# A two-phase block kernel: the second phase's preparation moved into the first phase's drain, the tail in halves, steps written out

## What was changed

The tiles that hold the second phase's weights, its first block and the staging of both get the place of the first phase's weights and token tiles (a class `Shared` lays both sets over one allocation). In the drain, turn 64, the first phase's DMA queue loads them once the last projections have been taken; turns 64 to 67 do the splits, the residual, the norm, the transposes and the token split of block 0 on VectorE, ScalarE, GpSimd and TensorE. The second phase starts with semaphores set as if it had done this itself, and the wait for the last store of `o` moves from the end of the first phase into the second phase's DMA queue. The first phase's steps are all written out. The last block's tail is done in two halves, and its GpSimd passes become VectorE passes. The down product waits for the gated ternary result half by half.

```diff
+class Shared:
+    def __init__(self, ctx, nc):
+        n_w, n_h, n_t = KH * WT * P, IPB * KH * T, NC * HID
...
+        ctx.enter_context(nc.sbuf_tensor("both", [P, 2 * n_w + 2 * n_h + 2 * n_t], F32))
+        self.at = 0
+        self.w_hi, self.w_lo = (self.take(n, [KH, WT * P], F32R) for n in ("w_hi", "w_lo"))
+        self.h_hi, self.h_lo = (self.take(n, [IPB, KH, T], F32R) for n in ("h_hi", "h_lo"))
+        self.hs, self.xt = (self.take(n, [NC, HID], F32) for n in ("hs", "xt"))
+        self.at = 0
+        self.wu_hi, self.wu_lo = (self.take(n, [KH, 2 * INTER], F32R) for n in ("wu_hi", "wu_lo"))
+        self.wd_hi, self.wd_lo = (self.take(n, [INTER_TILES, HID], F32R) for n in ("wd_hi", "wd_lo"))
+        self.wu_st = self.take("wu_st", [4, KH, T], F32)
...
 mamba_phase
         def run(eng, slot):
-            for j in range(HEAD):
+            for j in range(NSTEP + HEAD):
                 slot(0, j)
-            with eng.Fori(0, BATCH - 1) as b:
-                for j in range(HEAD, HEAD + SPB):
-                    slot(b, j)
-            for j in range(HEAD, TAIL):
-                slot(BATCH - 1, j)
...
 SyncE
+            def load_next_phase():
+                sp.wait_ge(s["z_taken"], 2 * NSTEP)
+                sp.wait_ge(s["dat_ready"], NI)
+                sp.wait_ge(s["h_stored"], 16 * NI)
+                sp.wait_ge(s["dt_done"], NI)
+                for n, dram in enumerate((o_dram, h_dram)):
+                    sp.dma_start(x1[:, n, :, :], dram[0:T, :].rearrange("(c p) n -> p c n", p=P)).then_inc(s["x1_loaded"], 16)
+                for m, n in enumerate(UP_ORDER):
+                    sp.dma_start(wu_st[:, m, :, :], ...).then_inc(s[f"wu_loaded{m}"], 16)
+                sp.dma_start(wd_st[:, :, :], w_dn.rearrange("(k p) n -> p k n", p=P)).then_inc(s["wd_loaded"], 16)
...
+                if k == NSTEP:
+                    load_next_phase()
...
-            sp.wait_ge(s["o_stored"], 16 * (NI + 1))
...
 GpSimd
+                if k == NSTEP:
+                    pool.wait_ge(s["ms2_done"], 1)
+                    pool.wait_ge(s["hs_done"], 4 * NI)
+                    pool.tensor_tensor(r1[:, :], ms[:, :], neg_half[:, :], ALU.pow).then_inc(s["r2_done"], 1)
...
 ScalarE
+                if k == NSTEP:
+                    next_squares()
+                    head_up(0)
+                if k == NSTEP + 1:
+                    next_scale()
+                    head_up(1)
+                if k == NSTEP + 2:
+                    head_up(2)
+                    head_up(3)
+                    act.wait_ge(s["wd_loaded"], 16)
+                    act.activation(wd_hi[:, :, :], wd_st[:, :, :], ACT.Copy).then_inc(s["wd_head"], 1)
...
 VectorE
+                if k == NSTEP:
+                    dve.wait_ge(s["x1_loaded"], 32)
+                    dve.tensor_tensor(x1[:, 0, :, :], x1[:, 0, :, :], x1[:, 1, :, :], ALU.add).then_inc(s["x1_done"], 1)
+                    dve.wait_ge(s["ssq2_done"], 4)
+                    dve.wait_ge(s["r1_done"], NI)
+                    dve.tensor_scalar(ms[:, :], ssq[:, :], 1.0 / HID, EPS, ALU.mult, ALU.add).then_inc(s["ms2_done"], 1)
+                if k == NSTEP + 1:
+                    rest_up(0)
+                    rest_up(1)
+                if k == NSTEP + 2:
+                    for kk in range(KH):
+                        dve.wait_ge(s["xt2_ready"], kk + 1)
+                        dve.tensor_copy(t_hi[:, kk, :], pj[kk][:, :]).then_inc(s["t_head"], 1)
+                        dve.wait_ge(s["t_head"], kk + 1)
+                        dve.tensor_tensor(t_lo[:, kk, :], pj[kk][:, :], t_hi[:, kk, :].bitcast(F32), ALU.subtract
+                                          ).then_inc(s["t_ready"], 1)
+                    rest_up(2)
+                    rest_up(3)
+                if k == NSTEP + 3:
+                    dve.wait_ge(s["wd_head"], 1)
+                    dve.tensor_tensor(wd_lo[:, :, :], wd_st[:, :, :], wd_hi[:, :, :].bitcast(F32), ALU.subtract
+                                      ).then_inc(s["wd_ready"], 1)
...
 TensorE
+                if k == NSTEP + 2:
+                    pe.wait_ge(s["x1r_done"], 4)
+                    for kk in range(KH):
+                        for c in range(NC):
+                            last = pe.transpose(pj[kk][:, c * CH:(c + 1) * CH], x1r[:, c, kk * P:(kk + 1) * P], ident[:, :])
+                        last.then_inc(s["xt2_ready"], 1)
...
 mlp_phase, SyncE
+            sp.wait_ge(both.o_stored, 16 * (NI + 1))
             run(sp, slot)
...
 mlp_phase, VectorE, last block
+                if known(i) and i == NI:
+                    p = (j - 1) % 2
+                    last_half(i, p, 0)
+                    last_norm(i, p, 0)
+                    last_half(i, p, 1)
+                    last_ternary(i, 0)
+                    last_norm(i, p, 1)
+                    last_ternary(i, 1)
+                    last_out(i, p, 0)
+                    last_out(i, p, 1)
+                    return
...
 mlp_phase, TensorE
                 if new:
                     pe.wait_ge(s["rest_done"], KI * (i + 1))
-                    if j:
-                        pe.wait_ge(s["f_done"], 2 * i)
                     for n in range(2):
...
+                        if j:
+                            wait_apart(pe, s["f_done"], 2 * (i - 1) + n + 1)
+                        down(i, n)
```

More of the change, by code:

```diff
@@ L1 @@
+import math
 from contextlib import ExitStack
@@ L50, in wait_apart, with take @@
     eng.wait_ge(sem, value)
+INTER_TILES = INTER // P
+UP_ORDER = (0, 2, 1, 3)
+class Shared:
+    def __init__(self, ctx, nc):
+        n_w, n_h, n_t = KH * WT * P, IPB * KH * T, NC * HID
+        self.nc = nc
+        self.ln2_c = ctx.enter_context(nc.sbuf_tensor("ln2_c", [P, KH], F32))
+        self.o_stored = ctx.enter_context(nc.semaphore("o_stored"))
+        self.base = -(-nc.sbuf_base // 32) * 32
+        ctx.enter_context(nc.sbuf_tensor("both", [P, 2 * n_w + 2 * n_h + 2 * n_t], F32))
[7 more added lines that the diff above has]
+        self.wu_st = self.take("wu_st", [4, KH, T], F32)
+        self.x1 = self.take("x1", [2, NC, HID], F32)
+        self.wd_st = self.take("wd_st", [INTER_TILES, HID], F32)
+        self.t_hi, self.t_lo = (self.take(n, [KH, T], F32R) for n in ("t_hi", "t_lo"))
+        self.x1r = self.take("x1r", [NC, HID], F32)
+    def take(self, name, shape, dt):
+        part = self.nc.alloc_sbuf_tensor_at(name, [P] + shape, dt, offset=self.base + 4 * self.at)
+        self.at += math.prod(shape)
+        return part
 def mamba_phase(nc, x, w_in, ln1, conv_w, conv_b, a_log, d_par, dt_bias, w_out, mnorm, c_t, w_mod,
-                h_dram, o_dram, mod_dram, a_dram, p_dram):
+                h_dram, o_dram, mod_dram, a_dram, p_dram, both, w_up, w_dn, ln2):
     ctx = ExitStack()
@@ L69, in mamba_phase @@
         zero = sb("zero", [HEADS, CH])
-        w_hi = sb("w_hi", [P, KH, WT * P], F32R)
-        w_lo = sb("w_lo", [P, KH, WT * P], F32R)
+        w_hi, w_lo, h_hi, h_lo, hs, xt = both.w_hi, both.w_lo, both.h_hi, both.h_lo, both.hs, both.xt
+        wu_hi, wu_lo, wd_hi, wd_lo, wu_st, wd_st = both.wu_hi, both.wu_lo, both.wd_hi, both.wd_lo, both.wu_st, both.wd_st
+        t_hi, t_lo, x1, x1r, ln2_c = both.t_hi, both.t_lo, both.x1, both.x1r, both.ln2_c
         w_o = sb("w_o", [P, YT, HID])
@@ L152, in mamba_phase @@
             "ds_ready chain_link chain_done y_ready skip_done gate_done sq_done acc_done "
-            "o_ready o_taken q_ready oms_done ry_done o_scaled o_stored").split()}
+            "o_ready o_taken q_ready oms_done ry_done o_scaled "
+            "ln2_loaded x1_loaded wu_loaded0 wu_loaded1 wu_loaded2 wu_loaded3 wd_loaded x1_done ssq2_done ms2_done r2_done "
+            "x1r_done xt2_ready t_head t_ready wu_head wu_ready wd_head wd_ready").split()}
+        s["o_stored"] = both.o_stored
         w_loaded = [sem(f"w_loaded{n}") for n in range(len(stages))]
@@ L500, in _, with head_up, next_squares, next_scale @@
             decay_exp(0)
+            def head_up(m):
+                n = UP_ORDER[m]
+                act.wait_ge(s[f"wu_loaded{m}"], 16)
+                for kk in range(KH):
+                    act.activation(wu_hi[:, kk, n * T:(n + 1) * T], wu_st[:, m, kk, :], ACT.Copy,
+                                   scale=ln2_c[:, kk:kk + 1]).then_inc(s["wu_head"], 1)
+            def next_squares():
+                act.wait_ge(s["ln2_loaded"], 16)
+                act.wait_ge(s["x1_done"], 1)
+                act.wait_ge(s["r1_done"], NI)
+                for c in range(NC):
+                    act.activation(x1r[:, c, :], x1[:, 0, c, :], ACT.Square, accum_out=ssq[:, c:c + 1]
+                                   ).then_inc(s["ssq2_done"], 1)
+            def next_scale():
+                act.wait_ge(s["r2_done"], 1)
+                act.wait_ge(s["ssq2_done"], 4)
+                for c in range(NC):
+                    act.activation(x1r[:, c, :], x1[:, 0, c, :], ACT.Copy, scale=r1[:, c:c + 1]).then_inc(s["x1r_done"], 1)
```

(154 more changed lines are left out.)

36 lines of the change are left out of this document (9 added, 27 removed).

## What the kernel has to compute

```python
def _L0_attn_ref(x, ...):                       # x: 4 x 1024 x 256, float32
    h = mamba2(rmsnorm(x, ln1_w), ...)          # 32 heads of 64, state 64, conv of 4 taps
    x = x + h
    hh = rmsnorm(x, ln2_w) @ mlp_in_w.T         # 256 -> 2048
    gate, up = (hh[..., :INTER], hh[..., INTER:])
    h2 = jax.nn.silu(gate) * up @ mlp_out_w.T   # 1024 -> 256
    return x + h2
...
mod = (_silu(L0_c) @ L0_wmod).reshape(L0_c.shape[0], 6, 1, -1)
sa, ca, ga, sb, cb, gb = (mod[:, 0], ..., mod[:, 5])
h = _layernorm(x, axis=-1) * (1 + ca) + sa
x = x + ga * _L0_attn_ref(h, ...)
h = _layernorm(x, axis=-1) * (1 + cb) + sb
x = x + gb * _L0_ffn_ref(h, ...)                # ternary x and ternary weights, 256 -> 256
return x
```

## Where the time went without the edit

| | |
|---|---|
| time, median of 3 runs | 1535.76 us (1534.26 to 1536.95) |
| the profiled execution's own time | 1537.21 us |
| its span in the profile | 1535.4 us |
| TensorE (PE) busy | 1395.4 us, 91% |
| VectorE (DVE) busy | 1197.0 us, 78% |
| ScalarE (ACT) busy | 817.7 us, 53% |
| GpSimd (POOL) busy | 944.1 us, 61% |

### One profiled run, no edit

One profiled execution on the slowest core, in us unless ns is written; L12 is line 12 of the kernel. 1 busy time (PEld: TensorE's weight loads), 2 busy tenths in 40 slices (PEclk: granted clock), 3 DMA queues, 4 the chain that ended last, 5 costly groups with the idle time before them and its releaser, 6 DMA issues. The chain is left out here.

```text
span 1535.4 us, 30806 instructions
## 1 busy us (share of the span) xinstructions
PE 1395.4 (91%) x10240; PEld 1124.9 (73%) x10240; DVE 1197.0 (78%) x2382; ACT 817.7 (53%) x2063; POOL 944.1 (61%) x699
## 2 busy tenths in 40 slices
PE   5689999999999999999999999999993899999994
PEld 3477777777777777777777777877772788888884
DVE  6888899889879989988998899898881655555552
ACT  5566656655655666566556556666653433333320
POOL 0278669758866876787688578768774033322222
PEclk7799999999999999999999999999997899999997
DMA  6533324323433342243334232433323211111110
GB/s 189 173 102 114 104 87 138 98 91 96 127 90 104 97 138 87 94 133 104 90 103 132 73 114 84 128 100 97 111 83 107 92 33 52 61 55 61 55 35 28
DMA packets 83068, 148.10 MB, mean 96 GB/s; under 512 B 9432, under 2 KB 47064, under 8 KB 82912
## 3 DMA queue, kind: packets, MB, share of 16 engines
q1 hardware_dynamic: 82912, 146.17, 30.6%
HBM read 131.44 MB, written 13.66 MB: 95 GB/s over the span
## 5 line engine op out<-in xcount | busy, mean ns | idle before, releaser
L380 POOL TENSOR_TENSOR dec<-dec,g_s 128x512 f32<-128x512 f32 x256 | 322.4, 1280 | 278.6 <-DVE w_end L784 184.3
L543 ACT ACTIVATE xw<-xdt,w_end 128x64 f32<-128x64 f32 x1024 | 257.7, 336 | 155.9 <-DVE w_end L784 151.3
L781 DVE TENSOR_TENSOR_SCAN dec<-a_bc,inj 128x512 f32<-128x512 f32 x256 | 297.3, 1202 | 19.0 <-issue 6.9
L689 DVE SCALAR_TENSOR_TENSOR xc<-pj,cw,xc 128x509 f32<-128x509 f32 (+2 forms) x384 | 261.9, 736 | 0.0
L917 PE MATMUL pj<-h_hi,w_hi 128*128 128x512 f32 x512 | 225.4, 440 | 17.6 <-DVE xc L689 17.6
L1061 PE MATMUL oa<-w_o,yb 128*128 128x256 f32 x1024 | 232.7, 380 | 0.0
L1061 PEld LDWEIGHTS oa<-w_o,yb 128*128 128x128 f32 x1024 | 192.6, 190 | 27.3 <-issue 0.2
L917 PE MATMUL pj<-h_hi,w_lo 128*128 128x512 f32 x512 | 206.5, 403 | 0.0
L917 PE MATMUL pj<-h_lo,w_hi 128*128 128x512 f32 x512 | 206.1, 403 | 0.0
L395 POOL TENSOR_TENSOR yb<-yb,xc 128x512 f32<-128x512 f32 x128 | 163.5, 1277 | 5.4 <-DVE xc L791 5.4
L405 POOL TENSOR_TENSOR acc<-acc,sq 128x512 f32<-128x512 f32 x120 | 155.0, 1291 | 11.4 <-POOL acc L405 8.0
(11 more groups left out here) (198 smaller groups left out, 2663.6 us busy)
## 6 DMA issues: line engine op xcount, KB each, us to landing
a_bc<-decay_scratch SPq DMA_DIRECT2D x128, 512.0 KB, 3.7
p_bc<-product_scratch SPq DMA_DIRECT2D x128, 256.0 KB, 4.0
dec<-w_in SPq DMA_DIRECT2D x17, 256.0 KB, 3.7
xt<-x SPq DMA_DIRECT2D x8, 512.0 KB, 4.8
h_scratch<-xt SPq DMA_DIRECT2D x8, 512.0 KB, 5.1
o_scratch<-o_acc SPq DMA_DIRECT2D x8, 512.0 KB, 5.4
x<-o_scratch SPq DMA_DIRECT2D x8, 512.0 KB, 3.8
hb<-h_scratch SPq DMA_DIRECT2D x8, 512.0 KB, 4.8
```

What stands on the lines that cost most here:

```text
L380: pool.tensor_tensor(d, d, g_s[:, m.q, :], ALU.mult).then_inc(s["m_done"], 1)
L543: last = act.activation(xw[:, c, h * HD:(h + 1) * HD], xdt[:, m.buf, c, h * HD:(h + 1) * HD], ACT.Copy, scale=w_end[:, m.buf, c, h:h + 1])
L689: dve.scalar_tensor_tensor(dst[:, off:T], bank[0:rows, 0:T - off], cw[0:rows, ch, k:k + 1], dst[:, off:T], ALU.mult, ALU.add).then_inc(ste ...
L781: dve.tensor_tensor_scan(dec[:, m.buf, h, :], a_bc[:, h, :], inj[:, :], 0.0, ALU.mult, ALU.add).then_inc(s["scan_done"], 1)
```

## On the chip

Run time went down by 2.1%.

The kernel after takes 1502.33 us (median of 4 runs, 1499.82 to 1505.15) against 1535.32 us before (4 runs, 1534.26 to 1536.95). The ratio is 0.9785, with a 95% interval of 0.9773 to 0.9797: 33 us faster. The profiled execution after took 1499.82 us with a span of 1498.0 us; it is the fastest of the four, and its first store of `o` comes at 258.2 us where that of before comes at 260.5.

The account below looks back on a forecast made before the run. TensorE was taken to bound the first phase, with nothing overlapping at the change of phase. Gains of 17 (change of phase less drain delay) + 10 (tail) + 3 (down product) + 7 (written-out steps) = 37 us gave 1498.5 us, range 1484 to 1512.

Parts of the forecast that it names:

- The change of phase: Between last store's issue and second phase's first product: 22.7 us shrink to about 1.5 us, some 21 us gone.
- The drain: End of the first phase: added preparation mostly falls into idle time, with 4 us of delay allowed; net gain 17 us.
- The tail: Last block, last residual addition to store: overlapping halves and shorter VectorE passes cut 22.5 us to about 12, 10 us gone.
- The down product's halves: Second phase: TensorE waits for one gated half instead of both, half a microsecond saved per block, 3 us.
- The written-out steps: First phase: writing steps out removes register arithmetic and loop branches, raising TensorE's busy share; counted as 7 us.
- The strongest way to the other side: Written-out program starves engines of instructions, 1 us lost in each of 48 formerly looped steps: about 1554 us; slower, chance 0.03.

## Afterwards

### Why the prediction was right

1498.5 us was forecast, with a range of 1484 to 1512, and 1502.33 measured. The direction and the places were right. The one term that was clearly off is the delay of the drain, put at 4 us and measured at 9.05; the others came within 1.5 us of their forecast, and 2.0 us came in a place that the sum did not have. (37 us off 1535.76 is 1498.8, 0.3 more than was written.)

The main cause of the 33 us is the second phase's preparation, done in the first phase's drain: from the last projection to the second phase's first product the kernel took 52.57 us before and takes 40.57 after, 12.0 us less. With the preparation alone changed, the kernel took 1520.08 us against 1535.7, and this stretch 40.62 us. Next comes the overlap of the last block's halves, 11 us: with the tail whole again the kernel took 1511.93 us.

- **The change of phase: right.** The prediction read 22.7 us from the last store's issue to the first product and left 1.5 us of barrier and identity matrix. The trace after shows 1.64 us: 21.05 gone.
- **The drain: the term that was mis-sized.** The prediction let "most" of the new work fall into idle time and "allow[ed] 4 us of delay". The drain, from the last projection to the last store of `o`, grew by 9.05 us, from 29.88 to 38.93. Idle time there was enough: VectorE was busy 9.40 of 29.88 us before. VectorE's work there grew by 15.0 us (to 24.43), where about 11 were counted, and it stood ahead of links of the chain that ends the drain, in the engines' order: VectorE added the residual and waited for ScalarE's squares before a skip addition (1.4 us), and the mean of the last output's squares stood behind four splits (3.0 us). And links of the chain ran slower: the products between the last two skip additions at a granted clock of 0.59 instead of 1.00, behind TensorE's longer wait (1.3 us), GpSimd's gating and sums beside VectorE's splits (1.45 us), and its power beside the 2.28 us split of the down weights, 3.00 us instead of 1.02 (2.0 us). With the mean put ahead of the last four splits of the up weights alone the kernel took 1499.22 us, 3.1 less, and the mean came 1.5 us after its product instead of 4.07.
- **The tail: right.** From the last residual addition to the end of the span, 10 us were forecast and 10.96 measured in the trace. The prediction named two reasons, halves that overlap and passes moved from GpSimd to VectorE. Only the first is borne out: with the passes on VectorE but the halves made to wait for one another the tail took 26.8 us, against 25.86 with whole passes on GpSimd and 14.90 with the overlap. Whether the overlap would give as much with the passes on GpSimd was not run.
- **The down product's halves: right.** TensorE's wait for them fell from 7.6 to 3.5 us, 4 us where 3 were forecast. The body of the second phase, from its first product to the last residual addition, takes 308.69 us after, 308.64 with the tail alone put back, and 312.44 with the preparation alone changed, where TensorE still waits for both halves: 3.75 us.
- **The written-out steps: near in size, right in half of the reason.** 7 us were counted; the traces show 5.6 (881.2 us with the loop put back from the first store of `o` to the last projection, 875.6 without; the medians, 1506.03 and 1502.33 us, differ by 3.7). The prediction read it from TensorE's busy share, 29.45 of 30 us in the written-out end against 860.55 of 900, and put it to register arithmetic and branches. Register arithmetic cost nothing that can be seen: the gain lies in the two intervals between stores that held a jump back of the loop (141.1 and 138.6 us became 136.3 and 136.0, while the others changed by 0.9 us at most), where VectorE had waited 6.9 us in two pieces for nothing that the profile shows, and where the queues that carry instructions show 8 packets in 20 us instead of 2 or 3. The Trainium skill says on its page "Runtime: NRT & Kernel Launch", section "Instruction fetch mechanics", that a taken branch breaks the sequential prefetch of instructions. The two waits of 3.4 us and the packets around them agree; which packet an engine waited for is not shown.
- **The strongest way to the other side did not come.** Written-out code shows no sign of starving an engine: from 200 to 1140 us no wait for nothing that the profile shows is left on VectorE, ScalarE or GpSimd, and TensorE's, 6.2 us in six, stand before the same product that waited 6.0 us in six with the loop.

What the sum did not hold: the second phase's body lost another 2.0 us with the preparation alone (314.42 us became 312.44), where one up product takes 389 ns in the median instead of 394. Over 768 such products this makes 3.8 us, and waits for ScalarE that are 2.0 us longer in all take the rest back. That the weights now lie elsewhere on chip is a cause of the shorter products that is only argued.

### What to carry to other kernels

Work put into a drain is free only where it neither stands ahead of a link of the chain that ends the drain nor slows one: look at each engine's order there and at what runs beside each link, not at idle time alone. Here 9 of 21 us were given back, and 3 of them came again by moving two calls. This serial tail gained from halves because one half's stages run beside the other's, not because the passes moved to an engine with shorter ones. A loop's cost can sit at its few jumps back: compare the intervals that hold one with those that don't before counting instructions per step.

### What the runs showed of the hardware

VectorE and GpSimd slowed each other in the drain. One split of 512 elements from two tiles in on-chip memory takes 0.745 us in the median and took up to 1.762 us beside GpSimd's additions (four took 5.78 us instead of 2.73), and those four additions took 6.49 us instead of 5.50. GpSimd's power of a 128x4 tile took 3.00 us beside VectorE's split of 2.28 us, 1.46 beside the shorter splits, and 1.02 before. The Trainium skill's page "SBUF — State Buffer", section "Who interferes with whom", says that a VectorE instruction with two SBUF inputs contends with a GpSimd instruction that reads SBUF; these rows agree. No run here separates the two by changing the operands alone.

TensorE's granted clock fell twice after, each time behind a pause. In the drain TensorE waited 2.22 us for VectorE's skip addition (0.85 us before), and from 1151 to 1155 us the granted clock is 0.59 (0.50 from 1153 us on, its lower level, 1.2 GHz), where it was 1.00 over the same products before. At the change of phase it had no product for 9.64 us (21.74 us before, ahead of the transposes): in the last 1.64 us the granted clock is 0.50, and the first up products take 0.63 us instead of 0.39. The shorter pause did not keep the clock up.
